# A graph network's convolution sums, built node-major or feature-major

### Which function is being tuned?

```python
def _hconv(x, src, dst, ew, w1, b1, w2, b2, g, b):
    h = jax.nn.relu(x @ w1 + b1)
    msg = ew[:, None] * h[src]
    agg = jax.ops.segment_sum(msg, dst, num_segments=x.shape[0])
    h = agg @ w2 + b2
    return jax.nn.relu(_bn(h, g, b))
...
h = _hconv(x, src, dst, ew, c1...)
h = jax.nn.relu(_bn(h, g1, b1))
h = _hconv(h, src, dst, ew, c2...)
h = _bn(h, g2, b2)
return jax.nn.relu(h + residual)
```

### What was edited?

In the two convolutions a step's product is taken the other way round. VectorE copies the pair's rows out of the ring into one of five fixed buffers `flow`; TensorE loads them, 128 features at a time, as weights, and streams the one-hot matrices (128 columns); the PSUM result has features on partitions, and `accT` is the same memory as `acc` in that layout. The transposes, their copies and the tile `AT` are gone. The relational stage is as it was.

```diff
+            if g.turned:
+                dve.tensor_tensor(acc[:, :, tile, :], acc[:, :, tile, :],
+                                  ps[k % NHOT][:, 0:D].rearrange("p (c m) -> p c m", c=KD),
+                                  ALU.add).then_inc(g.added, 1)
...
+        def copy_rows(s, k):
+            dve.reg_alu(main_slot, ids[k], 31, ALU.bitwise_and)
+            slot = dve.snap(main_slot, min_val=0, max_val=RING - 1)
+            dve.reg_alu(pair_no, ids[k], 11, ALU.logical_shift_right)
+            dve.reg_alu(need, pair_no, 1, ALU.max)
+            dve.wait_ge(g.pair_ready, need)
+            dve.tensor_copy(g.flow[:, k % NHOT, :, :],
+                            ring[:, bass.ds(slot, 1), :, :].rearrange("p u j f -> p (u j) f")).then_inc(g.flow_made, 1)
...
             for k in range(TURN):
                 s = TURN * i + k
...
                 make_hot(s, k)
+                if g.turned:
+                    copy_rows(s, k)
...
-                pe.wait_ge(g.pair_ready, need)
-                for j in range(2):
-                    last = pe.matmul(ps[k % NHOT][:, 0:g.width], hot[:, k % NHOT, j, :],
-                                     ring[:, slot, j, 0:g.width], start=(j == 0), stop=(j == 1))
+                if g.turned:
+                    pe.wait_ge(g.flow_made, s + 1)
+                else:
+                    pe.wait_ge(g.pair_ready, need)
+                if g.turned:
+                    for c in range(KD):
+                        for j in range(2):
+                            last = pe.matmul(ps[k % NHOT][:, c * P:(c + 1) * P],
+                                             g.flow[:, k % NHOT, j, c * P:(c + 1) * P], hot[:, k % NHOT, j, :],
+                                             start=(j == 0), stop=(j == 1))
...
         def pe_convolve(pe, z):
-            def turn_pair(q):
...
-                        last = pe.transpose(p_turn[q % 4][:, at:at + P], acc[:, n, c * P:(c + 1) * P], ident[:, :])
...
+            for r, (a0, a1) in enumerate(CH):
                 for c in range(KD):
...
                         last = pe.matmul(p_proj[(KD * r + c) % 4][:, 0:(a1 - a0) * P], W2[:, z, a, c * P:(c + 1) * P],
-                                         AT[:, a, a0 * P:a1 * P], start=(a == 0), stop=(a == KD - 1))
+                                         accT[:, a, a0:a1, :].rearrange("p n m -> p (n m)"),
+                                         start=(a == 0), stop=(a == KD - 1))
...
                     if z:
-                        pool.wait_ge(s_at[0], NQ)
-                        pool.memset(acc[:, :, 0:D], 0.0).then_inc(s_zero, 1)
+                        pool.wait_ge(s_p[0], KD * NR)
+                        pool.memset(accT[:, :, :, :], 0.0).then_inc(s_zero, 1)
```

More of the change, by code:

```diff
@@ L113, in gnn_program @@
     acc = sb("acc", [P, NT, W_GAT])
+    accT = acc[:, :, :].rearrange("p n f -> p (n f)")[:, 0:KD * NP].rearrange("p (c n m) -> p c n m", c=KD, m=P)
     acc_a = sb("acc_a", [P, NT, AW - 1])
@@ L141, in gnn_program, with __init__ @@
     class Steps:
-        def __init__(self, tag, scope, gat, attr=None, signals=sem, by_row=()):
-            self.gat, self.attr, self.width = gat, attr, W_GAT if gat else D
+        def __init__(self, tag, scope, gat, attr=None, signals=sem, by_row=(), turned=False, flow=None):
+            self.gat, self.attr, self.width, self.turned = gat, attr, W_GAT if gat else D, turned
             self.by_row = by_row
+            if turned:
+                self.flow_made = signals(tag + "_flow_made")
+                self.flow = flow
             if by_row:
@@ L255, in load_sorted_attr, with add_steps @@
         sp.sem_inc(g.attr_ready, NT)
-    def add_steps(dve, tag, g, hot, ps, acc, hot_a=None, aring=None, ps_a=None, between=None):
+    def add_steps(dve, tag, g, hot, ps, acc, hot_a=None, aring=None, ps_a=None, between=None, ring=None):
         regs = [dve.alloc_register(f"{tag}_tiles{k}") for k in range(TURN)]
@@ L288, in add_step @@
             dve.wait_ge(g.added, s + NHOT)
-            dve.tensor_tensor(acc[:, tile, 0:g.width], acc[:, tile, 0:g.width],
-                              ps[k % NHOT][:, 0:g.width], ALU.add).then_inc(g.added, 1)
+            if g.turned:
[3 more added lines that the diff above has]
+            else:
+                dve.tensor_tensor(acc[:, tile, 0:g.width], acc[:, tile, 0:g.width],
+                                  ps[k % NHOT][:, 0:g.width], ALU.add).then_inc(g.added, 1)
         def add_attr(s, k, tile):
@@ L309, in at_attr_slot @@
             return dve.snap(attr_slot, min_val=0, max_val=ARING - 1)
+        if g.turned:
+            ids = [dve.alloc_register(f"{tag}_ids{k}") for k in range(TURN)]
+            main_slot, pair_no, need = (dve.alloc_register(f"{tag}_{x}") for x in ("slot", "pair_no", "need"))
+        def copy_rows(s, k):
[6 more added lines that the diff above has]
+                            ring[:, bass.ds(slot, 1), :, :].rearrange("p u j f -> p (u j) f")).then_inc(g.flow_made, 1)
         def turn(i, first=False):
             dve.reg_load(regs, tiles[row:row + 1, bass.ds(TURN * i, TURN)])
+            if g.turned:
+                dve.reg_load(ids, slots[0:1, bass.ds(TURN * i, TURN)])
             for k in range(TURN):
@@ L361, in multiply_steps @@
                 pe.wait_ge(g.added, s + 1)
-                pe.wait_ge(g.pair_ready, need)
-                for j in range(2):
-                    last = pe.matmul(ps[k % NHOT][:, 0:g.width], hot[:, k % NHOT, j, :],
-                                     ring[:, slot, j, 0:g.width], start=(j == 0), stop=(j == 1))
+                if g.turned:
+                    pe.wait_ge(g.flow_made, s + 1)
+                else:
+                    pe.wait_ge(g.pair_ready, need)
+                if g.turned:
+                    for c in range(KD):
[3 more added lines that the diff above has]
+                                             start=(j == 0), stop=(j == 1))
+                else:
+                    for j in range(2):
+                        last = pe.matmul(ps[k % NHOT][:, 0:g.width], hot[:, k % NHOT, j, :],
+                                         ring[:, slot, j, 0:g.width], start=(j == 0), stop=(j == 1))
                 last.then_inc(g.step_done, 1)
@@ L1509, in _ @@
                         dve.drain()
-                    dve.memset(acc[:, :, 0:D], 0.0)
+                    dve.memset(accT[:, :, :, :], 0.0)
     middle()
@@ L1522, in tail @@
         ring_flat = ring[:, :, :, :].rearrange("p r j f -> p (r j f)")
-        AT = ring_flat[:, 0:KD * NP].rearrange("p (c n) -> p c n", c=KD)
-        G = ring_flat[:, KD * NP:2 * KD * NP].rearrange("p (c n) -> p c n", c=KD)
+        G = ring_flat[:, 0:KD * NP].rearrange("p (c n) -> p c n", c=KD)
         W1 = sb("t_w1", [P, 2, KD, D])
@@ L1532, in tail @@
         stage = sb("t_stage", [P, 5, D])
-        tmp = sb("t_tmp", [P, 6, D])
+        flow = sb("t_flow", [P, NHOT, 2, D])
+        tmp = flow[:, :, :, :].rearrange("p k j f -> p (k j) f")[:, 0:6, :]
         bn = sb("t_bn", [P, KD, NR, 6])
@@ L1540, in tail @@
         p_turn, p_proj = pt + ps[0:2], pf + ps[2:4]
-        PAIR = [(2 * q, min(2 * q + 2, NT)) for q in range(-(-NT // 2))]
-        NQ = len(PAIR)
         LN_GROUPS = [(0, 2), (2, 8), (8, 16), (16, NT)]
@@ L1549, in tail @@
         g_rel = Steps("agr", life, False, by_row=BY_ROW)
-        g_conv = [Steps(f"ag{tag}", life, False, by_row=BY_ROW) for tag in convs]
+        g_conv = [Steps(f"ag{tag}", life, False, by_row=BY_ROW, turned=True, flow=flow) for tag in convs]
         s_rows, s_row_at = sem("t_row_edges"), sem("t_row_at")
@@ L1556, in tail @@
         stored = [sem(f"t_stored{k}") for k in range(5)]
-        s_at, s_ata, s_atd, s_p, s_g, s_coef, s_sqrt, s_n1, s_n2 = (
+        s_p, s_g, s_coef, s_sqrt, s_n1, s_n2 = (
             [sem(f"t_{tag}_{x}") for tag in convs]
-            for x in ("turned", "even_copied", "odd_copied", "convolved", "evicted", "coefs", "sqrt", "normed",
+            for x in ("convolved", "evicted", "coefs", "sqrt", "normed",
                       "normed_again"))
@@ L1647, in pe_convolve @@
         def pe_convolve(pe, z):
-            def turn_pair(q):
[L1649 to L1654, removed]
-                        last = pe.transpose(p_turn[q % 4][:, at:at + P], acc[:, n, c * P:(c + 1) * P], ident[:, :])
[L1656 to L1661, removed]
+            pe.wait_ge(g_conv[z].added, T + NHOT)
+            for r, (a0, a1) in enumerate(CH):
                 for c in range(KD):
@@ L1666, in chunk @@
                         last = pe.matmul(p_proj[(KD * r + c) % 4][:, 0:(a1 - a0) * P], W2[:, z, a, c * P:(c + 1) * P],
-                                         AT[:, a, a0 * P:a1 * P], start=(a == 0), stop=(a == KD - 1))
+                                         accT[:, a, a0:a1, :].rearrange("p n m -> p (n m)"),
+                                         start=(a == 0), stop=(a == KD - 1))
                     last.then_inc(s_p[z], 1)
[L1670 to L1682, removed]
```

(7 more changed lines are left out.)

### What does the profiler show before the change?

How to read it: one execution, slowest core, us unless ns; L and a number is a source line. 1 busy time by engine, 2 the same in 40 slices (tenths; PEclk the granted TensorE clock), 3 DMA queues, 4 the chain that set the end, 5 groups by cost and what they waited for, 6 DMA issues and landing times. The chain is left out here.

```text
span 4847.1 us, 73953 instructions
## 1 busy us (share of the span) xinstructions
PE 2483.9 (51%) x11271; PEld 1741.3 (36%) x11272; DVE 2093.6 (43%) x5422; ACT 1408.3 (29%) x4626; POOL 2390.9 (49%) x2441
## 2 busy tenths in 40 slices
PE   6102646566512364566659255556255557255556
PEld 3102534444411253444434133334133335133334
DVE  7403974444401496444468133334133335133335
ACT  3002746666501364666667000002000003000002
POOL 6773026565375302555526655552555551655551
PEclk9556977777755697777779566668567668566667
DMA  4443433333243443333339322222222221322221
GB/s 135 119 109 91 128 102 102 101 104 91 59 122 103 112 127 101 97 97 103 91 89 277 97 79 83 82 80 72 85 80 83 79 80 36 86 80 81 78 84 37
DMA packets 347342, 465.60 MB, mean 96 GB/s; under 512 B 112234, under 2 KB 262989, under 8 KB 343829
## 3 DMA queue, kind: packets, MB, share of 16 engines
q0 software_dynamic: 111808, 284.19, 20.6%
q1 hardware_dynamic: 162276, 111.69, 8.2%
q10 hardware_dynamic: 72948, 67.02, 5.0%
HBM read 385.51 MB, written 76.97 MB: 95 GB/s over the span
## 5 line engine op out<-in xcount | busy, mean ns | idle before, releaser
L364 PE MATMUL t_ps<-t_ring,t_hot 128*128 x2640 | 1035.3, 558 | 972.4 <-ACTq L210 640.9
L171 POOL DMA_INDIRECT ring<-feat_d,srcC x784 | 759.5, 969 | 1048.8 <-ACTq L231 813.4
L364 PEld LDWEIGHTS t_ps<-t_ring,t_hot 128*128 128x128 f32 x2640 | 693.0, 280 | 1315.1 <-issue 1194.0
L171 POOL DMA_INDIRECT t_ring<-feat_d,srcC x756 | 715.3, 946 | 658.0 <-ACTq L205 322.6
L238 ACT ACTIVATE ring<-ring,exC 128x64 f32<-128x64 f32 x3136 | 817.1, 336 | 125.9 <-issue 124.9
L289 DVE TENSOR_TENSOR acc<-acc,t_ps 128x256 f32 x440 | 185.4, 421 | 891.8 <-PE t_ps L364 592.0
L364 PE MATMUL bank<-ring,arena 128*128 x1408 | 518.8, 504 | 76.2 <-ACT ring L238 37.8
L948 PE MATMUL wide<-arena 128*128 128x100 bf16 x4704 | 276.7, 217 | 466.7 <-issue 228.4
L171 POOL DMA_INDIRECT t_ring<-rel_d,relC x378 | 358.0, 947 | 284.0 <-ACTq L205 154.3
L547 POOL DMA_INDIRECT attr_d<-abuf,attr_pos x392 | 406.0, 1036 | 175.0 <-issue 119.1
L273 DVE TENSOR_SCALAR t_hot<-lane,dlocT,weightT 128x128 f32<-128x128 f32 x1320 | 399.9, 355 | 55.6 <-issue 46.7
(11 more groups left out here) (298 smaller groups left out, 2565.9 us busy)
## 6 DMA issues: line engine op xcount, KB each, us to landing
arena<-lo_d ACTq DMA_DIRECT2D x392, 128.0 KB
t_ring<-feat_d SPq DMA_DIRECT2D x1664, 1.0 KB
t_ring<-feat_d ACTq DMA_DIRECT2D x1664, 1.0 KB
rel_d<-mid_stage SPq DMA_DIRECT2D x25, 1024.0 KB
arena<-attr_d SPq DMA_DIRECT2D x98, 260.0 KB
abuf<-in_attr SPq DMA_DIRECT2D x56, 448.0 KB
t_ring<-rel_d SPq DMA_DIRECT2D x832, 1.0 KB
t_ring<-rel_d ACTq DMA_DIRECT2D x832, 1.0 KB
```

The costliest lines, as they stand in the source:

```text
L171: pool.indirect_dma_start(out=ring[:, u % RING, j, 0:D], out_offset=None, in_=table, in_offset=bass.IndirectOffsetOnAxis(ap=index[:, u, j: ...
L364: last = pe.matmul(ps[k % NHOT][:, 0:g.width], hot[:, k % NHOT, j, :], ring[:, slot, j, 0:g.width], start=(j == 0), stop=(j == 1))
```

### What were the times without the change?

| | before |
|---|---|
| median of 3 | 4863.35 us |
| profiled execution | 4848.88 us, span 4847.1 us |
| PE busy | 2483.9 us (51%) |
| PEld busy | 1741.3 us (36%) |
| DVE busy | 2093.6 us (43%) |
| POOL busy | 2390.9 us (49%) |
| L364 PE, all three stages | x2640, 1035.3 us busy |
| L289 DVE add into acc | mean 421 ns |
| L273 DVE one-hot, two a step | mean 355 ns |

### What happened to the run time?

Run time stayed within half a per cent, up by 0.36%.

The changed kernel took 4876.67 us (median of 17 runs, 4866.31 to 4885.13) and the kernel before, measured beside it, 4860.04 us (17 runs, 4838.61 to 4873.49). The ratio is 1.0036 with a 95% interval of 1.0025 to 1.0047: 16.6 us slower. The profiled execution took 4877.77 us, its span is 4876.0 us; that is 28.9 us over the profiled execution of before, of which 4.5 us had been lost before the first row fetch of the relational stage and 7.5 us in that stage, whose code is the same. Single traces therefore carry several microseconds of chance per stage, and I use the relational stage of each trace as its control.

A forecast was written before the change was run, and what follows sets the result against it. In the convolutions ScalarE's in-order queue of ready signals and single-row fetches, not TensorE, was taken to set the pace. 4863 us + 16 (last steps) - 12 (turning) + 6 (steady part) = 4873 us, range 4838 to 4930.

The forecast's parts named there:

- the last steps: 16 steps behind the last ready signal: from 1.05 to 1.5 to 1.6 us each, 8 us more per convolution, 16 for two.
- the turning: Before each convolution's product: 2.0 us to the first product and 34 later transposes removed, 6 us per convolution, 12 for two.
- the steady part: Convolution steps paced by ScalarE's queue: most added step work lies beside the path, only some extra waits, 6 us in all.
- The step with an own weight load for every short record: TensorE's convolution step: eight 128-column records, each with a weight load of 186 or 332 ns, at least 1.5 or 2.7 us.
- a period of 540/220 = 2.45 us a step: Steady part of a convolution: 2.45 us a step, exceeded by eight weight loads at the low clock, not at full clock.
- The granted clock: TensorE in the convolutions' steady part: busier, it should be granted more clock, leaving only some extra waits, 6 us in all.

The follow-up runs named there:

- the three runs without the chain: Changed kernel without its copies (0.9981); kernel before with an unchained, unread 512-column copy (0.9999); the same with every added instruction kept (1.0014).
- the run with the unchained copy: Kernel before plus an unread 512-column VectorE copy of an unchanging tile, no wait for the pair, added table loads and register work gone: 4825.14 us, 0.9999.

### Why was the prediction right in its total and wrong in two of its terms?

The forecast was 4873 us (4838 to 4930) with the kernel slightly slower; measured were 4876.67 us against 4860.04 us, ratio 1.0036 (1.0025 to 1.0047). Forecast were +16 us for the last steps, -12 for the turning and +6 for the steady part, +10 in all. Measured were +7, -11.4 and, as what is left, +21: 16.6 in all. The total came out because two errors met, which was luck.

**The main cause of the outcome.** In the kernel before, VectorE prepared the one-hot matrices up to five steps ahead and TensorE alone waited for ScalarE's signal that a pair of gathered rows was ready. The change puts a copy of the rows between signal and TensorE, in VectorE's queue, which works in order. VectorE then cannot run ahead, and whatever it does next (an add, a one-hot, a table load) stands in TensorE's way. With that copy and what belongs to it alone, and nothing turned, the kernel took 17.8 us more than before (ratio 1.0038, 1.0023 to 1.0053); with the turned products alone, and the copy left out, 9.3 us less (0.9981, 0.9968 to 0.9994). A chained copy that nobody read, TensorE reading the ring as before, cost 39.6 us (1.0087, 1.0072 to 1.0101); with as many instructions in VectorE's queue, but its wait for the pair turned into one that never holds it, its copy reading a fixed tile and TensorE waiting for the pair itself, the cost was 7 us by the ratio (1.0014, 0.9996 to 1.0032). So it is the chain, and not mainly the 201 us of copying or the register work; that the copy reads the ring was not tried apart from it. The Trainium skill, "TensorE: Matmul & The Clock Gate", in "Architectural detail: the array is 16× 32×32, not 1× 128×128", calls VectorE's queue strictly first in, first out. By that rule whatever stops it holds back everything behind, and the trace of the changed kernel agrees: the next compares and the next copy stood 3.41 us behind two table loads, and TensorE was idle for 3.42 us.

**Turning and its gain.** The forecast took away 6 us per convolution for transposes and the start of the first product. Measured: 27.9 to 22.2 us, 5.7 us. Right.

**The step with an own weight load for every short record.** The forecast priced a step of eight records by the duration of a weight load, 186 ns at full clock and 332 at low, hence 1.5 and 2.7 us, "at least". This was the first wrong step. Loads and matmuls overlap: in the run without the copy 77 records of 128 columns took 8.76 us, 0.91 us a step at full clock against 0.87 for four records of 256, and at the low clock consecutive records stood 0.213 us apart, 1.7 us a step, the same as four at 0.427. TensorE's busy time over the whole kernel rose by 6.4 us, from 2483.9 to 2490.3. The forecast also set these prices beside a period of 540/220 = 2.45 us a step. That period was wrong: the 540 us held 188 of the 220 steps, so it was 2.87 us, and eight records at the low clock would have stayed below it even at the forecast's 2.7 us.

**The last steps.** The forecast made the 16 steps behind the last row fetch 8 us longer per convolution, at 1.5 us each. They take 1.18 us each, set by VectorE: a copy of 0.42 us, an add of 0.41 and two compares in 0.60, partly overlapped. The stretch grew by 3.5 us, from 21.4 to 24.9 (24.9 with the copy alone too; 21.9 and 19.0 with the turned products and no copy). The term of 16 us was 7.

**The steady part.** The forecast held that most of a step's new cost lay beside the path, because ScalarE's queue sets the pace, and allowed 6 us in all. This was the other wrong step, and the one that made up for the first: the term of 6 us was 21. What the forecast left out is that VectorE's queue would now stand between ScalarE's signal and TensorE. By the sum 16.6 + 2 x 5.7 - 2 x 3.5 it is 21 us. The profiled executions show 9.1 and 12.5 us for the two convolutions, but also 7.5 us in the relational stage, the third stage of the same kind, whose code did not change, so the sum over many runs is the better measure, and it holds only as far as nothing else in the kernel changed. ScalarE's queue does set the pace, but it also waits for the pair three before to be used up; these waits rose from 13 and 12 us to 19 and 26. With a chained copy of 8 columns and TensorE reading the ring, the dearest of all runs (60 us over before), they were 28 and 39 us, and at most 15 us in each convolution of the three runs without the chain. ScalarE's other gaps of over 0.5 us, waits and table loads left aside, did not grow: 287 and 281 us before, 286 and 285 after. Letting ScalarE wait for the pair five before instead made both kernels faster (the one before by 13.6 us) and still left the changed one 11.7 us behind, so this wait is one way in which the chain costs, not the only one.

**The granted clock.** The forecast hoped for more of it from a busier TensorE. Over 500 us of the first convolution TensorE was busy 275.2 us before and 271.3 after, and the granted clock was 0.69 and 0.68; in the second it was busy 271.4 and 277.9 us, and the clock was 0.68 and 0.66. No more clock was granted in either.

**What stays open.** The copy alone (+17.8 us) and the turned products alone (-9.3 us) add up to 8.5 us, and the change measured 16.6 us; the intervals are wide enough for the two to agree, and I can't say whether the parts hurt each other. A chained signal costs 24 us more when TensorE then reads the ring through a register address than when it reads fixed buffers (1.0087 against 1.0038); its first record came 0.1 us later after each copy, which by the 50 or so waits per convolution explains some 10 us. With the copy that VectorE makes between signal and product cut from 512 columns to 8 neither variant became faster (1.0112 with TensorE on the ring, 1.0064 in the changed kernel with fixed weights); why less copying did not help, and in the changed kernel even seems to cost 15 us more, isn't shown, so what the chain costs can't be worked out from the length of the copy. ScalarE's single steps of waiting were not followed one by one.

### What carries over to other kernels?

Before work is put into another engine's queue, ask what that queue waits for, not how many microseconds it has free: an engine at 43% busy can still hold back its neighbour once a signal must pass through it in order. Keep the engine that prepares operands ahead of the data: let the consumer wait for the data itself, and give the preparing queue a lead that covers its table loads (moving the loads was not tried here). An orientation that makes twice as many matmuls of half the columns is not dearer for that here. When two parts of a change can be run singly, do so: here one part gained and the other lost more.

### What did the runs show of the hardware that I had not expected?

- Weight loads of 128x128 float32, listed at 186 to 333 ns, hid behind matmuls of 128 columns: records followed each other every 0.114 to 0.122 us at full clock and every 0.213 us at half.
- VectorE's copy of 128x512 float32 from on-chip memory took 0.42 us, where one from PSUM took 0.69 us. GpSimd's gathers beside it took 964 ns instead of 946 to 949 on the mean, 982 ns in the run with the unchained copy, and that run took no longer than before (0.9999), while the two runs with 8 columns copied had gathers of 946 to 948 ns and were slower. The Trainium skill, "SBUF — State Buffer", in "SBUF: two separate sides", states that such a copy locks GpSimd out while it runs and so holds up the DMAs it issues. The longer gathers fit that; here GpSimd waits some 150 us per convolution for free slots anyway, and the longer gathers cost nothing.
- Loading 20 registers from a table takes a queue 1.35 us, and 1.57 us each where two loads follow one another.
- The queues of SyncE, ScalarE and VectorE all show stretches in which each instruction comes 0.70 to 0.74 us after the last one, at the same moments on more than one engine (in the changed kernel ScalarE and VectorE at 3718.08 and 3718.09 us, again at 3719.54). In ScalarE's queue the gaps of over 0.5 us, table loads and its two kinds of wait left aside, made up some 290 of the 641 us of the row fetches in the kernel before, and most of them were of this size or a multiple of it. No run here says what they wait for.
